# A four-layer graph network on one core: last layer with gathers and final scatters in alternating groups of eight

## The diff under test

Gathers and scatters become helpers of one loop. The first 120 slots (`LEAD`, three blocks) are gathered alone; then the wait for the store of `XD`; then a group of eight gathers and a group of eight scatters, which are 120 slots behind, take turns; the last 121 scatters come alone. A scatter's wait now looks at the landing of the group two before it, where it looked at the one before, and it stands before each scatter. A gather's wait is as it was.

```diff
+def spaced(engine, landing, s):
+    n = s // BATCH - 2
+    if n >= 0:
         engine.wait_ge(landing[n], 16 * BATCH)
...
                 def _(pool):
-                    for s in range(T):
-                        paced(pool, gat_in, s)
+                    LEAD = 3 * QN
+
+                    def gather(s):
                         pool.indirect_dma_start(ring[:, s, :], None, t_last,
                                                 bass.IndirectOffsetOnAxis(idx2[:, s:s + 1], 0)
                                                 ).then_inc(gat_in[s // BATCH], 16)
-                    pool.wait_ge(dense_out, 16)
-                    for s in range(T + 1):
+
+                    def scatter(s):
                         if s % QN == 0 and s < T:
                             hold(pool, final_ok, s // QN + 1)
                         if s == T:
                             hold(pool, final_ok, NE + 1)
-                        paced(pool, sent, s)
+                        spaced(pool, sent, s)
                         pool.indirect_dma_start(fin, bass.IndirectOffsetOnAxis(home_i[:, s:s + 1], 0),
                                                 X[:, s, :], None).then_inc(sent[s // BATCH], 16)
+
+                    for s in range(LEAD):
+                        paced(pool, gat_in, s)
+                        gather(s)
+                    pool.wait_ge(dense_out, 16)
+                    for s0 in range(LEAD, T, BATCH):
+                        for s in range(s0, s0 + BATCH):
+                            paced(pool, gat_in, s)
+                            gather(s)
+                        for s in range(s0 - LEAD, s0 - LEAD + BATCH):
+                            scatter(s)
+                    for s in range(T - LEAD, T + 1):
+                        scatter(s)
                     all_landed(pool, sent, 0, T + 1)
                     all_landed(pool, gat_in, 0, T)
```

More of the change, by code:

```diff
@@ L62, in paced @@
     if s % BATCH == 0 and n >= first // BATCH:
+        engine.wait_ge(landing[n], 16 * BATCH)
+def spaced(engine, landing, s):
+    n = s // BATCH - 2
+    if n >= 0:
         engine.wait_ge(landing[n], 16 * BATCH)
```

## The program it belongs to

```python
h = jnp.maximum(_layernorm(x, axis=-1), 0.0)
h_src = h[src]                                   # gather of one row per edge
e = jnp.concatenate([h_src @ Ws.T, he @ Ws.T, h[dst] @ Ws.T], axis=1) @ Wa.T
msg = jnp.einsum('ei,eio->eo', h_src, W_rel[rel_type]) * e
x = x + jax.ops.segment_sum(msg, dst, num_segments=n_nodes)
```

## Baseline

| | |
|---|---|
| median of 3 runs | 6894.48 us (6887.48 to 6895.87) |
| profiled execution | 6897.89 us |
| its span | 6896.2 us |
| GpSimd (POOL) busy | 4305.8 us, 62% |
| VectorE (DVE) busy | 3660.9 us, 53% |
| TensorE (PE) matmul busy | 3030.1 us, 44% |
| ScalarE (ACT) busy | 1171.1 us, 17% |
| gathers of the last layer, first and last start | 5724.6 to 6314.0 us |
| final scatters, first and last start | 6315.2 to 6869.9 us |
| copy to the output issued | 6872.09 us |

### Its profile

The page is one execution under the profiler, slowest core; times in us unless marked ns, Lnnn a source line. Parts: engine busy times, 40 slices in busy tenths (PEclk is TensorE's granted clock), DMA queues, the critical chain, the costliest instruction groups (busy, mean ns, idle before and its releaser), DMA issues. The chain is left out here.

```text
span 6896.2 us, 44787 instructions
## 1 busy us (share of the span) xinstructions
PE 3030.1 (44%) x13056; PEld 2306.8 (33%) x13056; DVE 3660.9 (53%) x8917; ACT 1171.1 (17%) x1912; POOL 4305.8 (62%) x3949
## 2 busy tenths in 40 slices
PE   5688899963444344457655443111111003453000
PEld 2477655543333233356544333111111002332000
DVE  8744589975555466654436667433322086775000
ACT  0255554532222132211111100000000000000000
POOL 5666455556672666366656665788888805666665
PEclk9998999975655555556656665555555556776555
DMA  2122222221112222223322222222222243221001
GB/s 40 23 56 56 69 66 67 67 56 13 18 18 53 50 61 55 58 63 91 91 66 57 62 51 70 50 40 35 44 24 24 5 148 105 51 49 27 6 6 42
DMA packets 283354, 350.11 MB, mean 51 GB/s; under 512 B 133518, under 2 KB 204432, under 8 KB 281970
## 3 DMA queue, kind: packets, MB, share of 16 engines
q1 hardware_dynamic: 112158, 295.24, 12.9%
q0 software_dynamic: 169376, 41.40, 8.1%
q10 hardware_dynamic: 1576, 10.60, 0.6%
HBM read 231.06 MB, written 122.29 MB: 51 GB/s over the span
## 5 line engine op out<-in xcount | busy, mean ns | idle before, releaser
L2338 POOL DMA_INDIRECT acc<-l_rows,l_uniq x392 | 624.2, 1592 | 120.9 <-issue 108.6
L2559 POOL DMA_INDIRECT l_ring<-t_last,idx x392 | 396.6, 1012 | 401.2 <-ACTq L2554 207.5
L507 POOL DMA_INDIRECT pay<-in_x,gidx x392 | 459.6, 1173 | 243.7 <-DVE a_act_t L608 121.5
L1473 POOL DMA_INDIRECT g_ring<-t_gat,idx x392 | 409.7, 1045 | 319.1 <-POOLq L120 108.9
L2379 PE MATMUL ps_l<-l_msg,l_alike 128*128 128x16 f32 x784 | 176.1, 375 | 972.5 <-DVE l_msg L2442 972.5
L1803 POOL DMA_INDIRECT r_ring<-t_rel,idx x392 | 418.4, 1067 | 272.4 <-issue 107.9
L795 POOL DMA_INDIRECT t_sort<-pay,c_pos x392 | 385.8, 984 | 314.4 <-DVE c_pos L861 213.0
L2114 POOL DMA_INDIRECT r_ring<-t_rel,idx x392 | 386.5, 986 | 268.7 <-DMA r_ring<-t_rel,idx 119.8
L887 PE MATMUL ps_c<-plane,c_hit 128*128 128x400 f32 x1568 | 542.5, 499 | 0.7 <-ACT c_hit L813 0.7
L2324 POOL DMA_INDIRECT l_ring<-t_mix,idx x392 | 418.9, 1069 | 173.0 <-issue 116.5
L2379 PEld LDWEIGHTS ps_l<-l_msg,l_alike 128*128 128x128 f32 x784 | 170.9, 330 | 977.8 <-DVE l_msg L2442 977.8
(11 more groups left out here) (529 smaller groups left out, 8206.7 us busy)
## 6 DMA issues: line engine op xcount, KB each, us to landing
c_rows_d<-row_dst SPq DMA_DIRECT2D x98, 256.0 KB
l_keys<-row_at SPq DMA_DIRECT2D x49, 512.0 KB
l_typs<-row_typ SPq DMA_DIRECT2D x49, 512.0 KB
g_hs<-t_gat SPq DMA_DIRECT2D x30, 660.0 KB
acc<-r_zero SPq DMA_DIRECT2D x60, 320.0 KB
t_rel<-r_row SPq DMA_DIRECT2D x30, 640.0 KB
r_hs<-t_rel SPq DMA_DIRECT2D x30, 640.0 KB
d_gain<-acc SPq DMA_DIRECT2D x30, 640.0 KB
```

The lines of the kernel that those rows point to most:

```text
L507: pool.indirect_dma_start(pay[:, s, 8:PAY], None, x, bass.IndirectOffsetOnAxis(gidx[:, s:s + 1], 0)).then_inc(gat_in[s // BATCH], 16)
L1473: pool.indirect_dma_start(ring[:, s % (NR * QN), :], None, t_gat2, bass.IndirectOffsetOnAxis(idx2[:, s:s + 1], 0)).then_inc(gat_in[s // BA ...
L2338: pool.indirect_dma_start(acc[r], bass.IndirectOffsetOnAxis(uniq[:, s:s + 1], 0), rows[:, (s // ES) % RR, s % ES, :], None, compute_op=ALU.add
L2559: pool.indirect_dma_start(ring[:, s, :], None, t_last, bass.IndirectOffsetOnAxis(idx2[:, s:s + 1], 0)).then_inc(gat_in[s // BATCH], 16)
```

## On the chip

New time over old: 1.0026, so close to no change.

The changed kernel took 6914.17 us (median of 14 runs, 6902.95 to 6919.62) against 6894.96 us of the kernel before on the same chip (14 runs, 6886.49 to 6903.99): a ratio of 1.0026, 95% interval 1.0017 to 1.0034. It is slower by 19 us where 98 us less were forecast. The profiled execution took 6922.53 us, its span is 6920.8 us. It begins the last layer at 5734.7 us, 10 us later than the one of before, though no instruction ahead of that layer was changed; over all kernels of this study, which share that part, the start lies between 5709.6 and 5734.7 us. So the last layer is compared from its own first gather: 1171.5 us before, 1186.1 us after.

A forecast was written before the change was run, and what follows sets the result against it. The prediction took GpSimd's chain of gathers and scatters to bound the last layer: 6894 us less 45 (gather waits) and 57 (scatter waits), plus 4 (changes of direction), gives 6796 us, range 6780 to 6826 us.

The forecast's parts named there:

- GpSimd sets the end of the last layer: Last layer: GpSimd issues every gather, then every scatter, one DMA after another, and is never left waiting for compute.
- Less waiting for landings, 45 us at the gathers and 57 us at the scatters: GpSimd, last layer: 33 gather waits lose 1.36 us each, 45 us; scatter waits looking two groups back save 57 us.
- A wait before every scatter costs nothing once it is met: Last layer's scatters: a met wait adds nothing, as in the previous layer, each scatter with a wait and 0.30 us gap.
- Changes of direction between gathers and scatters, 4 us: GpSimd's alternating part: 67 changes of direction cost some 0.04 to 0.08 us, about 4 us added.
- VectorE can't become the limit: Last layer: VectorE needs some 8.6 us for eight slots and gets about 20 us while gathers and scatters alternate.
- The reserve: Last layer: `final_ok`, the count of finished blocks, is 15 groups ahead of the scatter that needs it.
- My strongest way to the other side: An alternating scatter costs 1.58 us as in the previous layer: 169 us more, 6965 us; slower by over 0.2% got 0.03.

## Afterwards

### Why the prediction was wrong

The forecast was 6796 us, and 6914.17 us were measured. It went point by point as follows.

GpSimd sets the end of the last layer, by its gathers and scatters: right, in both kernels.

Less waiting for landings, 45 us at the gathers and 57 us at the scatters: right in size. GpSimd's waits for landings fell by 127.8 us and its plain issue gaps rose by 27.3 us, 100.5 us together (43.8 us at the gathers, 56.7 us at the scatters).

A wait before every scatter costs nothing once it is met: right. With the waits at the heads of groups alone the kernel took 6907.87 us, the same within the spread.

Changes of direction between gathers and scatters, 4 us: right, and too small to matter (the first gather of a group takes 0.99 us, the next 0.95). Issues got longer by 17.9 us in all, since many took 1.09 us instead of 0.96 after some 200 DMAs at full pace, in the old order too; the forecast had no term for that.

"VectorE can't become the limit", since it works 8.6 us on eight slots and gets about 20 us: this is the step that failed. The busy time stayed the same, but VectorE waited 543 us for the count with which TensorE reports its products. From 5998 to 6490 us it finished a group of eight slots every 45 us, fell 11 groups further behind the gathers, and GpSimd then stood 97.1 us, in three waits, for blocks that weren't finished. The reserve was smaller than forecast too: the count of finished blocks was put 15 groups ahead of the scatter that needs it, but that count comes with the last slot of a block of 40, and at the first of the three waits 41 groups had been gathered and 30 were needed, a reserve of 11. I had checked the supply of gathered slots and VectorE's own work, and took the path from TensorE to VectorE to be as quick as before, since nothing in it was changed.

**The main cause.** While GpSimd issues indirect DMAs every 1.26 to 1.28 us without a pause, TensorE's counts get through to VectorE only once in 44.9 us, up to 77 us after the products that they report, where VectorE is given a group of eight slots every 20 us. In the kernel before, the waits that the change removes kept the mean distance at 1.48 us for gathers and 1.41 us for scatters, and the counts came in time. They looked like waste and were the brake. So against the 100.5 us saved on GpSimd stand 97.1 us of waits for blocks and 17.9 us of longer issues, and the layer became 14.5 us longer. What shows the cause: with the waits put back into the alternation the kernel took 6865.28 us, VectorE's idle before the product fell from 543 to 5 us and the 97 us vanished; with the old order and only the gathers' pauses taken away, VectorE's idle was 525 us; and with a memset of 0.22 us before each DMA, which waits for no landing, it was 6 us. By mean distance in the alternation: 1.28 us in the first 200 DMAs and then 1.37 to 1.42 us (the lag, 543 us), 1.38 us with the wait after each group of eight gathers alone (none in sight but before the last two groups, 29 us), 1.41 us with the memsets and 1.44 us with all waits put back (none, 6 and 5 us).

The reading of this is a backlog: something behind GpSimd's indirect DMAs keeps up with about one per 1.39 us, whoever issues faster fills it, and TensorE's counts suffer with it. That unpaused issues settle at 1.39 to 1.41 us after some 200 is measured; that the two belong together is argued.

The saving is also eaten where nobody depends on TensorE. With the scatters' pauses alone taken away from the kernel before, 55.6 us of idle time went, 21.6 us came back as longer issues once 200 scatters were out, and 15.3 us as a later end, since GpSimd needed 28 us to pass 48 waits that were met. The kernel gained 15 us of 57.

My strongest way to the other side, an alternating scatter of 1.58 us, did not happen: the median scatter stayed at 0.96 us. The previous layer, which I read for that price, could not have shown the lag: its gather and its scatter come mostly every 3.18 us, 1.59 us per DMA, and ScalarE's copy starts there 0.04 us after TensorE's last product (all 11 groups between 4500 and 4800 us).

What stays open is what the backlog consists of, and so whether TensorE's counts stand in the same line: that unpaused issue makes them late is shown, that they queue behind GpSimd's leftovers is only a reading. One number speaks against its simple form. With the gathers' pauses taken away in the old order, the first count that was 40 us late belonged to products that ended 48 us after the first gather; at 0.13 us too little per DMA some 5 us can have piled up by then (an estimate from the distances 1.26 and 1.39 us). For a common line speaks that 44.9 us over TensorE's 32 instructions per count (16 weight loads, 16 products) are 1.40 us each, the distance to which GpSimd's issues settle (an estimate as well).

It isn't the data: gathers mostly landed 2.0 to 2.5 us after their issue throughout. The Trainium skill, page "Perfetto Trace Analysis", section "DMA Instruction — SWDGE (GPSIMD)", says that the profiled end of such a DMA is the end of descriptor generation and not of the transfer. The trace agrees (0.95 us of busy time, 2.1 us to landing), but that doesn't explain a delay of another engine's count.

The rival that no run tests is the recording itself. In the trace of the kernel before, all 128 landing records of nearly every group of eight scatters are there; with the scatters' pauses taken away 14 to 34 of 128 are left from the second group on, and in the changed kernel 11 to 21 of 128 at the gathers of the alternation. With the wait after each group of gathers alone they thin out only from about 6540 us on, shortly before the first late count at 6631 us. So records go missing where the lag appears; with the memsets they do too (15 to 33 of 128 left at most gathers of the alternation), and there VectorE has no lag. Every run timed here was recorded, so no run shows whether the lag would be there without recording.

Nor is a limit of 1.39 us exact: it is the distance to which unpaused issues settle, and kernels at 1.38 and 1.41 us lie on its two sides.

### What to carry to other kernels

Before a wait on the engine that sets the end is taken away, work out the new mean distance of its issues, and look in the same trace for the longest stretch that has already run at that distance: eight issues at 1.26 us between pauses said nothing on five hundred. A pause can be the cheapest part of a schedule; here half of the pauses gave the lowest median of the study (6844.60 us, ratio 0.9949, 0.9930 to 0.9968, which overlaps with all pauses, 0.9963, and with the memsets, 0.9962), and none in the alternation gave a slower kernel than before. And when an engine has slack by its busy time, check each signal that it waits for as well, also those whose code the change does not touch. Count a reserve from the last slot that a count stands for, not from the first.

### What the runs showed of the hardware

- Indirect DMAs of 128 rows of 64 bytes: 0.95 us of issue and 0.30 us of gap, for about 200 in a row; from then on 1.09 us and 0.30 us, a distance of 1.39 to 1.41 us, for gathers and for scatters alike.
- After 393 scatters without a pause GpSimd needed 28 us for 48 waits that were all met, 17 of them 0.70 or 1.40 us long, where it took 4.4 us after paced ones.
- While GpSimd issued without a pause, TensorE's counts reached VectorE once in 44.9 us and up to 77 us after the products, in both orders of gathers and scatters, while VectorE's own counts reached TensorE within 0.1 us (TensorE starts at 6207.11 us, the pick ends at 6207.06) and gathers mostly landed after 2.0 to 2.5 us.
- A memset of 128x128 floats on GpSimd took 0.22 us, and the gap before the DMA behind it was 0.17 us instead of 0.30: the DMA came only 0.09 us later than without it.
